# Softmax reciprocals turned on TensorE and stored as 16 rows of 512 bytes

### Which function is being tuned?

```python
q = (ht @ Wq + bq).reshape(T, H, HD) / jnp.sqrt(jnp.float32(HD))
k = (hs @ Wk + bk).reshape(S, H, HD)
v = (hs @ Wv + bv).reshape(S, H, HD)
logits = jnp.einsum('thd,shd->hts', q, k)
logits = jnp.where(edge_mask[None] != 0, logits, NEG)
probs = jax.nn.softmax(logits, axis=-1)
ctx = jnp.einsum('hts,shd->thd', probs, v).reshape(T, D)
ht = ht + ctx @ Wo + bo                       # the token mask is left out here
ht = layer_norm(ht, ln2_scale, ln2_bias)
return x + ht + jax.nn.gelu(ht @ W1) @ W2
```

### Which lines change?

Six steps into the next pair, ahead of the sum of parts, TensorE multiplies the 128 x 16 reciprocals by the identity, which leaves them as 16 rows of 128 in an unused half of a PSUM bank. VectorE copies these behind the copy of the sum into a new tile `rdenT`, and SyncE stores that, 16 rows of 512 bytes, in place of the 2048 single elements; it does so in step 6 in place of step 2, behind the store of the sum. Two new semaphores order this. The wait for stored reciprocals ahead of the spreading at the end is now made for each group of rows by itself. The last pair's reciprocals are turned ahead of the last sum of parts, behind the first transposes of the last stage.

```diff
--- before.py
+++ after.py
@@ -59,6 +59,7 @@
 PV_LAG = 2
 SUM_LAG = PV_LAG + HG
 DEN_STEP = 2
+TURN_STEP = 6
 
 PR = 4
 PLACE = (0, 1, 3, 2)
@@ -110,6 +111,7 @@
         minrow = sb("minrow", [P, MR // 2])
         denrow = sb("denrow", [P, 2, 2, H])
         rden = sb("rden", [P, NB, H])
+        rdenT = sb("rdenT", [2 * H, P])
         half_neg = sb("half_neg", [P, GB])
 
         nmask_i = wo[0:NB, 0, 0:P].bitcast(I32)
@@ -270,6 +272,8 @@
         s_sumc = sem("sums_copied")
         s_cst = [sem(f"context_stored{r}") for r in range(2)]
         s_den = sem("denominators")
+        s_rt = sem("reciprocals_turned")
+        s_rtc = sem("turned_reciprocals_copied")
 
         s_wol = sem("output_weights_loaded")
         s_w3 = sem("ln2_and_bias_loaded")
@@ -520,15 +524,15 @@
             def store_reciprocals(i, p):
 
                 pair = i * PAIRS_IN_BODY + p
-                sp.wait_ge(s_den, pair + 1)
+                sp.wait_ge(s_rtc, pair + 1)
                 sp.nop(nofuse=True)
-                sp.dma_start(rden_scr[bass.ds(pair * 2, 2), :, :].rearrange("b h q -> q (b h)"),
-                             rden[:, bass.ds(pair * 2, 2), :].rearrange("q b h -> q (b h)"),
-                             allow_slow_non_contiguous=True).then_inc(s_dst, 16)
+                sp.dma_start(rden_scr[bass.ds(pair * 2, 2), :, :].rearrange("b h q -> (b h) q"),
+                             rdenT[:]).then_inc(s_dst, 16)
 
             def spread_reciprocals(g):
 
 
+                sp.wait_ge(s_dst, 16 * (NPAIR // NG) * (g + 1))
                 for h in range(H):
                     c, hh = h // HG, h % HG
                     sp.dma_start(
@@ -574,8 +578,9 @@
                 for p in range(PAIRS_IN_BODY):
                     if not (first and p == 0):
                         store(i, DC * p - 1)
+                    store(i, DC * p)
+                    if not (first and p == 0):
                         store_reciprocals(i, p - 1)
-                    store(i, DC * p)
                     if not last:
                         refill(i, p)
 
@@ -584,18 +589,17 @@
                 body(i, False, False)
             i = TRIPS - 1
             store(i, -1)
+            store(i, 0)
             store_reciprocals(i, -1)
-            store(i, 0)
             load_ahead()
             store(i, 1)
-            store_reciprocals(i, 0)
             sp.wait_ge(s_qk, (NPAIR - 1) * PCH + UCH * (HID_HEAD + 1))
-            sp.wait_ge(s_dst, 16 * (NPAIR - 1))
             spread_reciprocals(0)
             spread_reciprocals(1)
             sp.wait_ge(s_cn, NORM_PIECES)
             spread_reciprocals(2)
             store(i, 2)
+            store_reciprocals(i, 0)
 
 
             def load_target(g):
@@ -606,12 +610,11 @@
             sp.wait_ge(s_mx, NPAIR * PCH)
             sp.dma_start(xres, rows(x, 0)).then_inc(s_xr, 16)
             load_target(1)
+            store(TRIPS, -1)
             store_reciprocals(TRIPS - 1, 1)
-            store(TRIPS, -1)
             for r in range(2):
                 sp.wait_ge(s_cst[r], 16 * (NPAIR * DC // 2))
             load_context(NG - 1)
-            sp.wait_ge(s_dst, 16 * NPAIR)
             spread_reciprocals(NG - 1)
             for g in range(NG):
                 if g >= 1:
@@ -1122,6 +1125,12 @@
                 at = sum_at(i * (BU // HG) + v)
                 dve.tensor_copy(csum[:, v % 2, :], product_place(at)[1][:, 0:PAIR]).then_inc(s_sumc, 1)
 
+            def copy_reciprocals(pair, u):
+
+                dve.wait_ge(s_rt, pair + 1)
+                wait(dve, s_dst, 16 * pair)
+                dve.tensor_copy(rdenT[:], product_place(u)[1][0:2 * H, PAIR:PAIR + P]).then_inc(s_rtc, 1)
+
             def denominators(i, p):
 
                 pair = i * PAIRS_IN_BODY + p
@@ -1144,6 +1153,8 @@
                     copy_full(i, w - 1, 3)
                 if due(SUM_LAG) and (w - SUM_LAG) % HG == 0:
                     copy_sum(i, (w - SUM_LAG) // HG)
+                if w % H == TURN_STEP and due(H):
+                    copy_reciprocals((i * BU + w) // H - 1, w - PV_LAG)
                 if due(0):
                     masked_min(i, UCH * w + 2)
                 if due(1):
@@ -1255,6 +1266,7 @@
             copy_full(TRIPS, -1, 3)
             middle(0)
             copy_sum(TRIPS, -1)
+            copy_reciprocals(NPAIR - 1, -1)
             hidden_low(0)
             for g in range(NG):
                 if g + 1 < NG:
@@ -1398,6 +1410,7 @@
 
                     pe.wait_ge(s_ctx, n)
                     wait(pe, s_sumc, (n - 1) // HG)
+                    wait(pe, s_rtc, (n + 1 - TURN_STEP) // H)
                 if m % (TURNS // ROWS) == 0:
                     pe.wait_ge(s_exp, t + 1)
                 place = turn_place(n, m)
@@ -1437,6 +1450,14 @@
                                    start=True, stop=True)
                 mm.then_inc(s_sum, 1)
 
+            def turn_reciprocals(pair, u):
+
+
+                pe.wait_ge(s_den, pair + 1)
+                pe.matmul(product_place(u)[1][0:2 * H, PAIR:PAIR + P],
+                          rden[:, 2 * pair:2 * pair + 2, :].rearrange("p b h -> p (b h)"), ident[:],
+                          start=True, stop=True).then_inc(s_rt, 1)
+
             def step(i, w, first, over):
 
                 def due(lag):
@@ -1457,6 +1478,8 @@
                     turn_probs(i, w - 1, 1)
                 if due(PV_LAG):
                     context(i, w - PV_LAG)
+                if w % H == TURN_STEP and due(H):
+                    turn_reciprocals((i * BU + w) // H - 1, w - PV_LAG)
                 if due(SUM_LAG) and (w - SUM_LAG) % HG == 0:
                     sum_parts(i, (w - SUM_LAG) // HG)
                 if due(0):
@@ -1580,9 +1603,11 @@
             context(TRIPS, -1)
             project_out(1, (2, 3))
             turn3(0)
+            turn_reciprocals(NPAIR - 1, -1)
             sum_parts(TRIPS, -1)
             drained()
             pe.wait_ge(s_sumc, NPAIR * DC)
+            pe.wait_ge(s_rtc, NPAIR)
             for g in range(NG):
                 ffn1(g)
                 ffn2(g, range(GB - 1))
```

### What did one profiled run look like?

One profiled execution on the slowest core, in us unless ns is written; L12 is line 12 of the kernel. 1 busy time (PEld: TensorE's weight loads), 2 busy tenths in 40 slices (PEclk: granted clock), 3 DMA queues, 4 the chain that ended last, 5 costly groups with the idle time before them and its releaser, 6 DMA issues.

```text
span 680.6 us, 19058 instructions
## 1 busy us (share of the span) xinstructions
PE 626.6 (92%) x7673; PEld 426.8 (63%) x7673; DVE 555.4 (82%) x1036; ACT 525.6 (77%) x802; POOL 257.8 (38%) x388
## 2 busy tenths in 40 slices
PE   5999899998998999899799979997999998999998
PEld 3565566665665656566456646665665666789887
DVE  6997799988997999799689968996998987866733
ACT  3666799989997999799689968997998984533541
POOL 3585065036205503530452056014504651713511
PEclk9999899999998999899989989998999998999999
DMA  8988810600240051006002400330071222320110
GB/s 308 336 189 223 286 22 10 186 11 3 70 133 2 10 181 17 2 9 189 9 2 64 141 2 10 142 56 1 11 257 48 64 72 40 93 74 22 61 63 32
DMA packets 55617, 58.71 MB, mean 86 GB/s; under 512 B 19534, under 2 KB 46955, under 8 KB 53355
## 3 DMA queue, kind: packets, MB, share of 16 engines
q1 hardware_dynamic: 55530, 57.50, 28.7%
HBM read 42.74 MB, written 8.46 MB: 75 GB/s over the span
## 4 chain that ended last, share of the span: by engine, by line
PE 56%; DVE 27%; issue 4%; ACT 1%; another core or an unknown queue 1%; POOL 0%; DVEq 0%; POOLq 0%
DVE prob L1114 20%; PE score L1369 14%; PE trA L1425 10%; PE pv L1425 8%; DVE probT L1094 4%; PE trA L1408 3%; PE pv L1408 3%; PE score L1511 2%; PE trA L1535 1%; PE trB L1535 1%; PE trA L1537 1%; PE trA L1536 1%; PE trB L1536 1%; PE trC L1408 1%; PE trB L1537 1%
## 5 line engine op out<-in xcount | busy, mean ns | idle before, releaser
L1114 DVE CUSTOM_DVE_ANT_0 prob<-score,mask 128x1024 f32<-128x1024 f32 x256 | 307.8, 1221 | 43.6 <-PE score L1369 40.2
L872 ACT ACTIVATE prob<-prob,minrow 128x2048 f32<-128x2048 f32 x128 | 256.1, 2001 | 1.1 <-POOL minrow L745 0.4
L1369 PE MATMUL score<-kst,qst 128*128 128x512 f32 x512 | 174.4, 441 | 14.5 <-DVE minhalf L1114 10.1
L745 POOL TENSOR_SCALAR minrow<-minhalf 128x1 f32<-128x1 f32 x128 | 36.9, 288 | 308.1 <-DVE minhalf L1114 301.9
L678 POOL TENSOR_SCALAR mask<-mask 128x256 f32<-128x256 int32 x112 | 120.7, 1078 | 8.9
L1369 PEld LDWEIGHTS score<-kst,qst 128*128 128x128 f32 x512 | 82.2, 191 | 63.7 <-DVE minhalf L1114 36.5
L1408 PEld LDWEIGHTS pv<-ident,prob 64*128 64x128 f32 x1024 | 73.6, 139 | 41.9 <-issue 15.5
L1408 PEld LDWEIGHTS trA<-ident,prob 64*128 64x128 f32 x1024 | 73.3, 139 | 41.0 <-DVE probT L1094 16.0
L1408 PE MATMUL pv<-ident,prob 64*128 64x64 f32 x1024 | 88.7, 227 | 5.3 <-ACT probT L886 2.8
L1408 PE MATMUL trA<-ident,prob 64*128 64x64 f32 x1024 | 88.3, 227 | 4.6 <-DVE probT L1094 1.1
L1408 PE MATMUL trC<-ident,prob 64*128 64x64 f32 x1024 | 89.8, 229 | 0.8 <-issue 0.8
(11 more groups left out here) (164 smaller groups left out, 969.1 us busy)
## 6 DMA issues: line engine op xcount, KB each, us to landing
mask<-in_adj SPq DMA_DIRECT2D x8, 2048.0 KB, 8.6
qst<-parts_scr SPq DMA_DIRECT2D x28, 256.0 KB, 9.7
kst<-qst SPq DMA_DIRECT2D x48, 128.0 KB, 2.5
parts_scr<-mask SPq DMA_DIRECT2D x6, 512.0 KB, 6.5
ctx_scr<-csum SPq DMA_DIRECT2D x16, 128.0 KB, 2.0
mask<-in_L_gnn_W SPq DMA_DIRECT2D x2, 1024.0 KB, 6.3
htin<-in_L_gnn_h_target SPq DMA_DIRECT2D x4, 512.0 KB, 5.5
mask<-in_x SPq DMA_DIRECT2D x4, 512.0 KB, 4.2
```

Of the source, the lines that this page charges most:

```text
L745: pool.tensor_scalar(minrow[:, t % (MR // 2):t % (MR // 2) + 1], minhalf[:, 2 * t % MR:2 * t % MR + 1], minhalf[:, (2 * t + 1) % MR:(2 * t ...
L872: act.activation(a, a, ACT.Exp, bias=minrow[:, t % (MR // 2):t % (MR // 2) + 1], scale=-1.0, accum_out=denrow[:, p % 2, c, h:h + 1]).then_ ...
L1114: dve.tensor_tensor_reduce(out=prob[:, PLACE[t % PR], half * CH:(half + 1) * CH], in0=score[n % 2][:], in1=mask[:, p % 2, c, half * CH:(ha ...
L1369: mm = pe.matmul(score[n % 2][:, k * GT:(k + 1) * GT], qst[:, p % 2, h, c * P:(c + 1) * P], kst[:, h, at:at + GT], start=True, stop=True)
```

### How fast was the old version?

| what | value |
|---|---|
| time, median of 3 runs | 680.64 us (679.16 to 685.1) |
| profiled execution, its own time | 682.39 us |
| its span, the length of the trace | 680.6 us |
| mean granted TensorE clock | 0.977 |
| busy PE (TensorE) | 626.6 us, 92% |
| busy DVE (VectorE) | 555.4 us, 82% |
| busy ACT (ScalarE) | 525.6 us, 77% |
| busy POOL (GpSimd) | 257.8 us, 38% |
| chain that ended last | PE 56%, DVE 27%, issue 4%, ACT 1%, another core or an unknown queue 1% |

### What did the forecast say?

In the loop over the pairs PE and DVE hand work to each other without slack, so a pause of either, or work added to either, sets the end. 680.6 - 22 + 3 gave about 661 us, range 654 to 672.

### Did it help?

Faster: a run takes 3.8% less time than it did.

| | median | lowest to highest |
|---|---|---|
| before | 679.87 us (10 runs) | 677.19 to 685.1 |
| changed | 654.52 us (10 runs) | 653.12 to 655.7 |

The ratio is 0.962, 95% interval 0.960 to 0.964: the change takes 25.4 us off. The profiled execution has a span of 652.7 us (680.6 before) and a mean granted TensorE clock of 0.997 (0.977 before).

What follows compares the result with a forecast made beforehand.

Steps and rivals of the forecast that it cites:

- The forecast that the pause belonged to the store: In the pair loop: the once-per-pair pause, 8.8 to 11 us behind the reciprocal store, comes from its 2048 small writes.
- something else at this place in a pair paused: In the pair loop: the pause is not the store's and stays, only new work is seen, 684 us; no separate chance given.
- The gain: In the pair loop: removing the pauses saves 18 to 25 us, taken as 22.
- The price: Eight added PE products and DVE copies, one of each in the last stage, cost 2 to 4 us, taken as 3.
- The earlier reading back of the reciprocals at the end: At the kernel's end: the earlier spreading of the reciprocals is worth nothing, since the chain passes by it.

### Why was the prediction right, with two of its terms mis-sized?

**The main cause.** The 2048 reciprocals of a pair went to DRAM as single elements of 4 bytes, and from about 7 us after each such store until 9 to 11 us after it VectorE and ScalarE stood still and TensorE ran out of work. With the same element store put beside the new row store, where nobody reads it, the changed kernel took 681.39 us instead of 654.52; the kernel before took 681.45 on that chip. With these extra elements sent to SBUF, in the same 2064 packets, it took 654.37 us. The old kernel storing 128 rows of 64 bytes, at the old place and with no turn at all, took 653.18 us. So the gain is the removal of the 4-byte writes to DRAM; the new place and the new waits are not needed for it, and the number of packets alone does no harm. Whether the writes to DRAM hurt by their size or by being 2048 was not separated: the rows of 64 bytes changed both.

The Trainium skill, "DMA: Bandwidth & Descriptors", section "Why small descriptors are slow (HBM only)", says that transfers from SBUF to SBUF are spared the penalty of small descriptors. The landings agree: 2.9 us to landing in SBUF, against a wait of 10.6 us of SyncE's queue for a landing in DRAM in the kernel before, the row of which follows (us in total, times, longest us). The DMA engines themselves were busy equally long with either destination, about 1.2 us.

```profile
SPq L593 <- DMA rden_scr<-rden: 10.6, 1, 10.6
```

**The forecast that the pause belonged to the store** held. It was argued from timing alone: one pause in each pair, always 9 to 11 us behind the store, in no other step. The runs above show it. The forecast named the 2048 small writes; small writes in that number to SBUF are harmless, so the destination belongs to the cause.

**The rival, that something else at this place in a pair paused (code being fetched, say),** fell: the pause came back with an extra store at the same place, did not come when the elements went to SBUF from there, and moved along when the store was moved by four steps (that kernel took 665.04 us).

**The gain was put at 22 us and was about 27.** The seven half pairs with a store were 27.4 us too long, and the loop shrank by 26.2 us, from 459.6 to 433.4, with the new work in it. The pauses on VectorE are 18.4 us of that. The prediction took a middle value between the pauses and the lengths of six such stretches, because it counted the start of a pair among the causes of the longer stretches. The start of a pair costs nothing: with 64-byte rows half pairs with it last 28.94 to 28.96 us, and so do the others but one (29.26). The missing part is TensorE's clock, a term that the sum did not have. Behind five of the seven pauses (1.93, 2.80, 3.55, 4.17 and 2.75 us) the granted clock fell to 0.50, and those five half pairs were 8.7 us longer than their pauses explain (23.9 us against 15.2). The 32 products of probabilities and values right behind the pause, 1.86 us long elsewhere on the chain, took 3.2 to 3.6 us there, 7.9 us more in all, and VectorE waited a second time for the scores behind them, 8.6 us in all. Behind the first pause (2.05 us) and the last (1.19 us) the clock stayed at 1.00, the same products took 1.93 and 2.12 us, and these half pairs were 1.8 and 1.7 us too long, 0.3 us more than the two pauses together. So most of the 8.7 us goes with the clock, and little with the refilling of the pipeline; no run held the clock fixed to show the two apart.

The Trainium skill, "TensorE: Matmul & The Clock Gate", section "Part 1: The HAM clock gate", says that the clock of the array is set by how busy PE has been. The rows agree: PE worked 1.37 of 4.30 us in the longest pause, and then had 0.51 of its clock for 6.6 us. The length of a pause alone does not tell whether the clock falls: it fell behind the one of 1.93 us and not behind the one of 2.05.

**The price was put at 3 us and is about 1.4 in the loop.** The turn shows as two PE operations of 0.27 us, issued in one stretch with the sum's, and the copy is 0.27 us on VectorE, right behind the sum's copy. In the loop a half pair with a turn lasts 29.2 us, one in the kernel with 64-byte rows 28.9 to 29.0 nearly throughout: some 0.2 us each. From the first to the last copy of a sum the two kernels take 433.4 and 432.0 us, and seven turns lie between. The price of the eighth, in the last stage, was not separated.

**The sum.** 680.6 - 22 + 3 is 661.6 and was put down as 661. Gain and price were both off to the same side, so the measured 654.52 us lies only just inside the range that began at 654.

**The earlier reading back of the reciprocals at the end was put at nothing,** and nothing was found to come from it: with the old waits kept and only 64-byte rows stored, the time is the same within its interval. The stage behind the last copy of a sum was 1.4 us shorter than before in the changed kernel (107.4 us), but 109.0 us long with the extra element stores, which have the same early reading back.

**What stays open.** The profile does not show which signal is held up between an element store and the end of the pause. VectorE's wait is put down to TensorE's transposes in some pairs and to "remote" in others; TensorE's own records show those transposes done (near 399 us) well before VectorE goes on (403.38 us), and the ends of PE operations are modelled. That the element stores to DRAM cause it is shown; the way by which they reach the engines is not.

### What carries over to other kernels?

When several engines stop together and resume together (here 0.02 to 0.13 us apart), with a releaser that the profile cannot name or that had long been done, look back some 10 us for a transfer that writes single elements to DRAM, even a tiny one of 8 KB whose packets look finished long before. Give such a store rows, by turning the tile first (some 0.2 us a turn here), or by keeping SBUF's own order and turning when it is read, which no run here tried; 64 bytes a row were enough here. Price a pause by the stretch that holds it (27.4 us here) and not by the idle time alone (18.4 us), since TensorE's clock may charge for it again afterwards.

### What did the runs show that was not expected?

- The same element store costs 25.7 us for six pairs in step 2 of a pair and 11.7 us in step 6. In step 2 VectorE and ScalarE stand still together; in step 6 ScalarE was still at work (2.12 of 2.30 us in the pause that was looked at).
- A transfer of 2064 packets of 4 bytes from SBUF to SBUF, six times in the loop, cost nothing measurable (654.37 us, of two runs, against 654.52).
- In the last stage the granted clock over the first 9.2 us was 0.81 in the kernel before and with 64-byte rows, and 1.00 in the changed kernel and with the extra elements to SBUF; this stage took 108.8, 108.7, 107.4 and 107.4 us. With the extra elements to DRAM, which has the same turn there, the clock was 0.81 (109.0 us), so the turn is not shown to be what held it up.
